# The first layer's last update, statistics and factors move into the second layer's opening iterations

### Which function is being tuned?

```
mod = swish(c) @ w_mod + b_mod            # per sequence: shift, scale, gate, twice
xn  = ln(x) * (1 + sc_msa) + sh_msa
qkv = xn @ w_qkv + b_qkv                  # first layer: q and k are normalised per head
attn = softmax(q k^T * HD ** -0.5)
x   = x + g_msa * (attn v @ w_proj + b_proj)
xn2 = ln(x) * (1 + sc_mlp) + sh_mlp
h   = gelu(xn2 @ w1 + b1)
x   = x + g_mlp * (h @ w2 + b2)
```

### Which lines change?

The last group's update is no longer done in the first layer's MLP stage; nor are its statistics and factors. The four results stay in PSUM, b2, the gates and the place of the update keep their addresses, and the second layer does the work: the bias adds ahead of VectorE's first iteration, the gate products and GpSimd's adds to x in iteration 0, statistics and factors in iteration 1. Six new semaphores order it. Two memsets of GpSimd and the first loads of gates wait for the buffers that they share with the leftover.

```diff
-def statistics(dve, res, s, bn, mv, idle, column, t):
-    dve.wait_ge(s["x"], t + 1)
+def statistics(dve, res, s, bn, mv, idle, column, t, n=None):
+    n = t if n is None else n
+    dve.wait_ge(s["x"], n + 1)
...
-def factors(pool, res, s, t):
-    pool.wait_ge(s["ve"], t + 1)
+def factors(pool, res, s, t, n=None):
+    n = t if n is None else n
+    pool.wait_ge(s["ve"], n + 1)
...
+        def shared(there, name, shape):
+            if l == 0:
+                homes[name] = there.put(name, shape)
+            return homes[name]
...
-                b2 = there.put("b2", [P, C])
+                b2 = shared(there, "b2", [P, C])
...
-        fgate = there.put("fgate", [P, GROUP, C])
-        fupd = room.over("gate0").put("fupd", [P, GROUP, C])
-        tp, qp, sp_, op = (k.ps(n, [P, 2, 512]) for n in ("tp", "qp", "sp", "op"))
+        fgate = shared(there, "fgate", [P, GROUP, C])
+        fupd = shared(room.over("gate0"), "fupd", [P, GROUP, C])
+        tp, qp, sp_, op = banks
...
+        LEFT = T - GROUP
+        left = {n: k.sem("left_" + n) for n in ("fed", "upd", "x", "bn", "ve", "rs")} if l == 1 else None
+        def settled(g):
+            return l == 1 or not isinstance(g, int) or g < NG - 1
...
# DMA queue, load of the gates
+                        if l == 1 and isinstance(t, int) and t == 0:
+                            sp.wait_ge(left["x"], GROUP)
...
# DMA queue, end of a layer
+                if l == 0:
+                    sp.wait_ge(fgate_in, 2 * 16 * NG)
...
# GpSimd, opening
+                for v in vals:
+                    pool.memset(v[:, :, :, :, :], 0.0).then_inc(s["started"], 1)
+                if l == 1:
+                    pool.wait_ge(left["fed"], GROUP)
                 for u in range(2):
                     pool.memset(qks[u][:, :, :, HD:HS], 0.0).then_inc(s["init"], 1)
-                for v in vals:
-                    pool.memset(v[:, :, :, :, :], 0.0).then_inc(s["started"], 1)
...
# GpSimd, end of an attention iteration
+                    if l == 1 and isinstance(i, int) and i == 0:
+                        for j in range(GROUP):
+                            pool.wait_ge(left["upd"], j + 1)
+                            pool.tensor_tensor(res["x"][:, LEFT + j:LEFT + j + 1, :], res["x"][:, LEFT + j:LEFT + j + 1, :], fupd[:, j:j + 1, :],
+                                               ALU.add).then_inc(left["x"], 1)
+                    if l == 1 and isinstance(i, int) and i == 1:
+                        for j in range(GROUP):
+                            factors(pool, res, left, LEFT + j, j)
...
# GpSimd, MLP
-                    if within(g, NG):
+                    if within(g, NG) and settled(g):
...
-                        if l == 0 and within(g, NG):
+                        if l == 0 and within(g, NG) and settled(g):
                             factors(pool, res, f, GROUP * g + j)
...
# VectorE, end of an attention iteration
+                def left_over(i):
+                    if i == 0:
+                        for j in range(GROUP):
+                            dve.wait_ge(left["fed"], j + 1)
+                            dve.tensor_tensor(fupd[:, j, :], fupd[:, j, :], fgate[:, j, :], ALU.mult).then_inc(left["upd"], 1)
+                    if i == 1:
+                        for j in range(GROUP):
+                            statistics(dve, res, left, bn, mv, idle_dve, 3, LEFT + j, j)
...
+                        if l == 1:
+                            left_over(i)
...
# VectorE, ahead of the first attention iteration
+                if l == 1:
+                    for j in range(GROUP):
+                        dve.tensor_tensor(fupd[:, j, :], yp[j][:, 0:C], b2[:, :], ALU.add).then_inc(left["fed"], 1)
...
# VectorE, MLP
-                        if m == LAG - 1 and within(i - 2, NG):
+                        if m == LAG - 1 and within(i - 2, NG) and settled(i - 2):
                             f_update(i - 2)
...
-                        if l == 0 and within(i - 2, NG) and m in STAT:
+                        if l == 0 and within(i - 2, NG) and settled(i - 2) and m in STAT:
...
# ScalarE: probabilities of tile 0; iteration FIRST - 1
+                    if l == 1 and isinstance(t, int) and t == 0:
+                        act.wait_ge(left["upd"], GROUP)
...
+                        if l == 1 and i == FIRST - 1:
+                            act.wait_ge(left["rs"], 2 * GROUP)
...
# TensorE: scores of tile 0
+                    if l == 1 and isinstance(t, int) and t == 0:
+                        pe.wait_ge(left["fed"], GROUP)
...
# program(): the PSUM banks are allocated once for both layers
+                    banks = [k.ps(n, [P, 2, 512]) for n in ("tp", "qp", "sp", "op")]
```

More of the change, by code:

```diff
@@ L191, in modulate @@
     dve.tensor_tensor(dst, dst, rows(shift), ALU.add).then_inc(done, 1)
-def statistics(dve, res, s, bn, mv, idle, column, t):
-    dve.wait_ge(s["x"], t + 1)
+def statistics(dve, res, s, bn, mv, idle, column, t, n=None):
+    n = t if n is None else n
+    dve.wait_ge(s["x"], n + 1)
     dve.bn_stats(bn[:, :], res["x"][:, ds(t, 1), :]).then_inc(s["bn"], 1)
-    wait_apart(dve, idle, column, s["bn"], 2 * t + 1)
+    wait_apart(dve, idle, column, s["bn"], 2 * n + 1)
     dve.bn_aggr(mv[:, :], bn[:, :]).then_inc(s["bn"], 1)
-    dve.wait_ge(s["bn"], 2 * t + 2)
+    dve.wait_ge(s["bn"], 2 * n + 2)
     dve.tensor_scalar(res["nm"][:, ds(t, 1)], mv[:, 0:1], -1.0, None, ALU.mult)
     dve.tensor_scalar(res["ve"][:, ds(t, 1)], mv[:, 1:2], EPS, None, ALU.add).then_inc(s["ve"], 1)
-def factors(pool, res, s, t):
-    pool.wait_ge(s["ve"], t + 1)
+def factors(pool, res, s, t, n=None):
+    n = t if n is None else n
+    pool.wait_ge(s["ve"], n + 1)
     pool.tensor_tensor(res["rs"][:, ds(t, 1)], res["ve"][:, ds(t, 1)], res["mhalf"][:, 0:1], ALU.pow).then_inc(s["rs"], 1)
-    pool.wait_ge(s["rs"], 2 * t + 1)
+    pool.wait_ge(s["rs"], 2 * n + 1)
     pool.tensor_tensor(res["nb"][:, ds(t, 1)], res["nm"][:, ds(t, 1)], res["rs"][:, ds(t, 1)], ALU.mult).then_inc(s["rs"], 1)
@@ L580, with one_layer @@
 PROJ_BANK, PV_BANK = 0, 1
-def one_layer(nc, w, res, dram, out, l, aw, mw, first, sems):
+def one_layer(nc, w, res, dram, out, l, aw, mw, banks, homes, first, sems):
     with ExitStack() as ctx:
@@ L1511, in program @@
         aw = attention_tensors(k, small[:, 9:10])
-        mw = None
+        mw, banks, homes = None, None, {}
         for l in range(2):
@@ L1521, in program @@
                     mw = mlp_tensors(k)
-                one_layer(nc, w, res, dram, out, l, aw, mw, first, sems.sems)
+                    banks = [k.ps(n, [P, 2, 512]) for n in ("tp", "qp", "sp", "op")]
+                one_layer(nc, w, res, dram, out, l, aw, mw, banks, homes, first, sems.sems)
 def constants():
```

### Where does the old version spend its time?

One profiled execution on the slowest core, in us unless ns is written; L12 is line 12 of the kernel. 1 busy time (PEld: TensorE's weight loads), 2 busy tenths in 40 slices (PEclk: granted clock), 3 DMA queues, 4 the chain that ended last, 5 costly groups with the idle time before them and its releaser, 6 DMA issues. The chain is left out here.

```text
span 2209.8 us, 68067 instructions
## 1 busy us (share of the span) xinstructions
PE 2125.4 (96%) x23773; PEld 1930.0 (87%) x23773; DVE 1638.6 (74%) x3594; ACT 1358.0 (61%) x3125; POOL 968.2 (44%) x1984
## 2 busy tenths in 40 slices
PE   5799999999999999999979999999998999999998
PEld 4689999999979888888858999999997899999997
DVE  7898888888877777777757777677776666666664
ACT  5788888888853333333339888888886433333331
POOL 3777777777743444444432333333333323233331
PEclk8899999999999999999989999999999999999999
DMA  8300000000010000000120000000000110111111
GB/s 276 102 20 21 18 20 18 18 20 18 22 25 23 23 11 21 21 21 21 35 65 13 19 19 16 19 16 18 16 18 22 33 44 22 43 43 43 43 40 36
DMA packets 63515, 74.08 MB, mean 34 GB/s; under 512 B 7136, under 2 KB 60264, under 8 KB 63412
## 3 DMA queue, kind: packets, MB, share of 16 engines
q1 hardware_dynamic: 62540, 71.22, 11.8%
q10 hardware_dynamic: 872, 1.48, 0.2%
HBM read 61.76 MB, written 10.91 MB: 33 GB/s over the span
## 5 line engine op out<-in xcount | busy, mean ns | idle before, releaser
L1257 ACT ACTIVATE l_hid<-at_qp,b 128x512 f32<-128x512 f32 x192 | 131.6, 685 | 383.3 <-PE at_qp L1458 383.3
L1016 DVE CAST l_h_hi<-l_hid 128x512 fp32r<-128x512 f32 x288 | 142.0, 493 | 250.9 <-ACT l_hid L1257 249.7
L208 POOL TENSOR_TENSOR rs<-ve,small 128x1 f32 (+1 forms) x192 | 139.3, 726 | 282.4 <-DVE ve L202 271.1
L1018 DVE TENSOR_TENSOR l_h_lo<-l_hid,l_h_hi 128x512 fp32r<-128x512 f32 x288 | 228.4, 793 | 9.9
L156 PE MATMUL at_qp<-wqkv_hi,l_x_hi 128*128 128x432 f32 x512 | 207.5, 405 | 12.9 <-ACT l_qk L1086 8.0
L781 POOL TENSOR_TENSOR l_x_lo<-l_xs,l_x_hi 128x256 fp32r<-128x256 f32 x128 | 93.5, 731 | 214.6 <-ACT l_x_rest L1062 214.4
L157 PE MATMUL at_qp<-wqkv_lo,l_x_hi 128*128 128x432 f32 x512 | 186.5, 364 | 0.0
L1357 PE MATMUL at_sp<-l_kT,l_qT 18*64 18x64 f32 x8192 | 178.5, 224 | 0.8 <-PE at_sp L1357 0.7
L1357 PEld LDWEIGHTS at_sp<-l_kT,l_qT 18*64 18x64 f32 x8192 | 142.9, 133 | 34.5 <-issue 27.6
L1471 PE MATMUL at_sp<-w_hi,l_h_lo 128*128 128x288 f32 x576 | 170.9, 297 | 0.0
L1469 PE MATMUL at_sp<-w_hi,l_h_hi 128*128 128x288 f32 x576 | 170.5, 296 | 0.0
(11 more groups left out here) (212 smaller groups left out, 6603.7 us busy)
## 6 DMA issues: line engine op xcount, KB each, us to landing
l_gate<-gate SPq DMA_DIRECT2D x256, 72.0 KB, 2.6
l_fgate<-gate SPq DMA_DIRECT2D x64, 288.0 KB, 4.3
x<-in_x SPq DMA_DIRECT2D x8, 1152.0 KB, 8.8
out_x<-x SPq DMA_DIRECT2D x16, 576.0 KB, 5.2
first_m_lo_raw<-in_mod_w SPq DMA_DIRECT2D x4, 864.0 KB
w_lo_raw<-in_fc_w SPq DMA_DIRECT2D x6, 432.0 KB, 6.2
w_lo_raw<-in_fc_w SPq DMA_DIRECT2D x4, 576.0 KB, 6.0
wqkv_rest<-qkv_rows SPq DMA_DIRECT2D x128, 6.8 KB
```

The costliest lines, as they stand in the source:

```text
L1018: dve.tensor_tensor(h_lo[:, m % 3, :], hid[:, m % 3, :], h_hi[:, m % 3, :], ALU.subtract).then_inc(f["hlo"], 1)
```

### What were the times without the change?

| | before |
|---|---|
| time, median of 3 (lowest to highest) | 2214.97 us (2214.94 to 2215.88) |
| the profiled execution's own time | 2211.82 us |
| its span | 2209.8 us |
| TensorE busy, share of span | 2125.4 us, 96% |
| VectorE / ScalarE / GpSimd busy | 74% / 61% / 44% |
| TensorE's share of the chain that ended last, as printed | 46% |

### What was predicted before the run?

The prediction took the kernel to be bound, where the change acts, by a hand-over between the layers that leaves TensorE idle. It summed 8.5 - 0.3 + 0.8 = 9.0 us gained, giving 2206.0 us, range 2203.2 to 2208.8 us.

### Faster or slower?

The edit hardly moved the run time (-0.46%).

| | before | after |
|---|---|---|
| time, median of 6 (lowest to highest) | 2215.78 us (2214.94 to 2221.12) | 2207.24 us (2205.73 to 2208.98) |
| ratio to before, 95% interval | | 0.9954 (0.9943 to 0.9965) |
| the profiled execution's own time | 2211.82 us | 2206.11 us |
| its span | 2209.8 us | 2204.0 us |
| TensorE's last product of the first layer to the second layer's start | 10.6 us | 1.7 us |

The account below looks back on a forecast made before the run.

Parts of the forecast that it names:

- the barrier would follow TensorE's last product directly: At the hand-over between the layers: barrier near 1128.6 us, 8.9 us earlier, counted as 8.5 us.
- The 0.4 us that the forecast set aside for branches: At the layers' barrier: 0.4 us allowed for branching that was hidden in the wait, taken off 8.9 us.
- the moved work would be almost free in the opening: Second layer's opening: 0.3 us charged for bias adds, nothing for products, adds to x, statistics and factors, as engines idle.
- 0.3 us for the bias adds: Second layer's opening: 1.8 us on VectorE ahead of its first tile, mostly within its wait for transposes; 0.3 us charged.
- The strongest way to the other side: Second layer's opening: in-order queues put 15 us on its path against 8.9 us gained; 2221 us; slower by over 0.2%: 0.03.
- The term for the clock: Second layer's opening: TensorE's shorter pause may keep the clock, sparing some 2.5 us, or lose it; 0.8 us gain counted.

### Why was the prediction right, and the term that missed?

**The main cause is the earlier meeting of the engines at the end of the first layer.** The forecast was that the barrier would follow TensorE's last product directly, 8.5 us earlier. It does: 10.6 us lay between that product and the second layer's start, now 1.7 us do, 8.9 us less, and the kernel is 8.5 us faster (2215.78 to 2207.24 us). That the distance is the cause, and not the kind of work or TensorE's clock, is shown by three kernels in which useless products kept TensorE's clock up for all but 3.4 us around the boundary: with nothing moved, with statistics and factors moved and with all moved the distance was 10.7, 7.5 and 1.7 us, the kernels took 2213.5, 2211.4 and 2203.3 us, and from the second layer's start to the end their profiled executions took 1071.5 to 1071.6 us in all three. The middle kernel's step from the first, 2.2 us, is within the scatter of the runs; the step to the last, 8.0 us, is not. The 0.4 us that the forecast set aside for branches was not needed: the engines started 1.68 us behind TensorE's end, as they had started 1.70 us behind GpSimd's end before.

**That the moved work would be almost free in the opening held, as far as the runs can tell.** The forecast charged 0.3 us for the bias adds and nothing for the rest. In the trace the first tile is scaled 1.84 us behind the layer's start, against 1.78 us before, so the bias adds cost 0.06 us. With the moved work left out altogether the kernel took 2206.65 us against the changed kernel's 2207.24 us, a difference within the scatter, which would hide 2 or 3 us. With the clock held in both, the second tile's scaling came 8.84 us behind the start with the moved work there and 8.71 us with none of it. What the statistics and factors may do to the clock further on is open, as said below.

**The strongest way to the other side, that in-order queues would put 15 us of moved work on the opening's path, did not come about.** The chain that ended last in this stretch goes through GpSimd's memsets, its low part of the first tile and TensorE's products, and not through any instruction that was moved. The forecast's words for this way, 8.1 us and as much again, make 16.2 us and not its 15; in the trace of before the four statistics took 3.8 us and the four factors 0.74 us each, which makes 14.8 us.

**The term for the clock missed.** The forecast counted 0.8 us won, because TensorE's pause shrank from 11.4 to 2.5 us. The clock fell to 0.50 all the same, near 1129.2 us, and came back 10.8 us behind the layer's start, against 8.7 us before. In the two profiled executions the rest of the kernel, from the layer's start to its end, took 3.0 us longer after the change (1075.4 us against 1072.3 us), and each loss stands at a stretch of half clock: 0.5 us up to the third tile, 1.5 us at another fall from 1156.5 to 1159.9 us, about 1 us between attention and MLP of the second layer. The medians lost less: of the 8.9 us at the boundary 8.5 us are left. The 0.8 us was not won, then; that the term's sign is negative rests on 0.4 us, which is less than the scatter. With products that kept TensorE at work in the opening the changed kernel took 2203.3 us instead of 2207.2 us, in two series, 0.9942 and 0.9954 of before; the intervals overlap, so this points to a cost of the clock and does not show its size.

**The number was closer than its terms.** The forecast of 2206.0 us was 1.2 us low. Of this 0.8 us is no term of it: the kernel before had a median of 2214.97 us when the forecast was made and of 2215.78 us in the runs beside the changed kernel. The gain itself was put at 9.0 us and came out at 8.5 us. The missing clock term was about 1.1 us, and the two allowances that were not needed, 0.4 us for branches and most of the 0.3 us for the bias adds, hid over half of it; that is luck.

Open is the cause of the second fall of the clock, 24 to 28 us behind the layer's start. Of the seven kernels that were run, four have statistics and factors in the opening (the changed one among them), and it stood in all five of their profiles, and in none of the three kernels that don't have them there; from the fourth to the fifth tile it took 9.5 to 10.4 us where it stood, and 8.3 us where not. TensorE's own pauses don't tell the two sorts apart: with the clock held at the boundary the engine idled 2.6 us between 8 and 24 us behind the start with nothing moved and 2.5 and 2.6 us in the two kernels that fell, and its pause of 1.5 us for ScalarE's probabilities stands in the kernel before and in the changed one. So the runs point at the moved statistics and factors, with one or two profiles of each kernel, and none of them shows how they would act on the clock.

### What carries over to other kernels?

At a hand-over where all engines meet, look for what the last engine does while the others have nothing left: work whose outcome is needed late can go behind the meeting, into an opening whose engines wait anyway, and its own length then hardly counts. The gain to expect is the distance from the busiest engine's last instruction to the last instruction of the engine that everyone waits for, here 8.9 us for 8.5 us measured. Don't add a bonus for the clock because a pause got shorter, and don't judge a change of this size by one profiled execution of each side.

### What did the runs show of the hardware that was not expected?

A pause of TensorE of 2.5 us was followed by 0.50 of granted clock for 10.2 us, while one of 11.4 us had 17.1 us of it, 8.4 of them before the next layer began; seen from the layer's start the shorter pause was slower to recover. That is one execution of each: in the kernel with the moved work left out the same pause of 2.5 us had 6.8 us of it. In both of the first two the clock fell 2.2 us behind TensorE's last product. The level is one of two, 0.50 (1.2 GHz) and 1.00 (2.4 GHz). The Trainium skill ("TensorE: Matmul & The Clock Gate", Terms) puts the penalty of a throttled stretch at its length times the missing share of the clock, an estimate of 8.5 us for the 17.1 us before. The runs show less: TensorE was busy for only 5.4 us of that stretch, and keeping the clock up from TensorE's last product to the boundary and 11 products behind it brought the second tile 1.0 us nearer to the layer's start (9.75 to 8.71 us) and the time to 0.9990 of before.

Executions of one and the same kernel scatter with the mean granted clock: 17 runs of the kernel before went from 2211.8 us at 0.986 to 2219.1 us at 0.979, almost as much as the change is worth. The tie is loose: in another series of 22 the fastest, 2209.9 us, stood at 0.983. Which is cause and which effect was not tested.

VectorE's four gate products took 744 ns on average in their old place and 452 ns in their new one, and the average hides two sorts (columns: count, duration ns least/median/most, first to last start), first in before, then in after:

```profile
L1008 DVE TENSOR_TENSOR l_fupd<-l_fupd,l_fgate x4: 447/744/1043, 1128.4 to 1130.1; 128x288 f32<-128x288 f32 x4
```

```profile
L944 DVE TENSOR_TENSOR l_fupd<-l_fupd,l_fgate x4: 451/452/452, 1131.5 to 1132.6; 128x288 f32<-128x288 f32 x4
```

In before the first two took 447 and 448 ns, and the two that started when GpSimd was already adding to x took 1043 and 1039 ns; GpSimd's adds took 937 to 1002 ns beside them and 787 ns when VectorE had no such product left. In after GpSimd was writing constants beside all four. The Trainium skill ("SBUF — State Buffer", SBUF: two separate sides) has VectorE and GpSimd lock a shared pair of ports against each other where VectorE reads two inputs from SBUF and GpSimd reads SBUF too; the trace agrees, 2.7 us of products having become 1.6 us.
